# Shared expert of a macaron block: the gate's activation and its products rearranged

## The chip, the cores and the metric

The kernel runs on one core of a Trainium2 chip. The metric is the device time of one execution in microseconds (us). TensorE (PE in the profile, PEld for its weight loads), VectorE (DVE), ScalarE (ACT), GpSimd (POOL) and SyncE (SP, which only issues transfers here) each run a queue of their own in order and meet at semaphores.

## The reference, cut to what matters

The block is `x + 0.5 FFN(LN(x))`, then `x + Attn(LN(x))` (a spectral attention with a cumulative sum over tokens), then `x + 0.5 FFN(LN(x))` with the same weights, on 8192 tokens of 256 floats. One FFN is a mixture of experts:

```
shared_out = silu(xf @ sw1) * (xf @ sw3) @ sw2          # 256 -> 512 -> 256, all tokens
s = sigmoid(xf @ router_w.T)                            # 8 experts
top 2 of s + bias, gates = chosen s / their sum
routed_out = sum over the two experts of gate * gelu(xf @ ew1[e]) @ ew2[e]
```

Here silu(h) = h * sigmoid(h). Everything is float32.

## The kernel before, in words

Matrix products are kept near float32 by splitting each operand into a high part (rounded by an ACT copy) and a low part (the rest, a DVE subtraction, helper `low`, L1027), and adding three products (helper `three`, L733 to L735). Each FFN has a phase A and a phase B; the attention stands between the two FFNs. Layer 0 is the first FFN, layer 1 the second.

Phase A takes the tokens in 16 chunks of 512. Per chunk it normalises (ACT, tile `rows`, L573), transposes on PE (L758), splits the transposed rows (`xth` by ACT, `xtl` by DVE), computes the router's logits (PE L767, L768), transposes these (L777), takes the sigmoid of the router (ACT, `prob`, L563), chooses two experts (DVE, function `route`, from L1076), counts places in the experts' lists with a small product on PE (`ranks`, L784), works out the list slots (DVE, `places`, L1155), and has POOL scatter every row to the lists in DRAM (L452). Beside this runs the shared expert in four quarters m of 128 hidden columns: PE `hidden(m)` fills two banks of PSUM with h1 = x sw1 and h3 = x sw3; ACT writes an activation of h1 to `gate_u[m % 2]` (L539); DVE multiplies it there (L1162, L1164) into u; ACT copies the high part `uh` (`high_u`) and DVE subtracts the low part `ul` (`low_u`); when all four quarters are there, PE `down` multiplies with sw2 in two halves, and DVE adds that to X (L1227). `gate_u` and the PSUM banks have two places, so hidden(m + 2) on PE waits for u of quarter m, and the activation of quarter m + 2 waits for `ul` of quarter m.

The order of work is written out by hand, one function `step` per engine. PE: router of the next chunk, hidden(3) of this one, the logits' transposes, hidden(0) and hidden(1) of the next, ranks, the first half of down with the transposes of the chunk after next in its middle, hidden(2), the second half of down. ACT: `high_u` of quarters 0 and 1, the activation of quarter 2, a copy of the logits, `high_u(2)`, the activation of quarter 3, the router's sigmoid, `high_u(3)`, the next chunk's activation of quarter 0, `rows`, that of quarter 1, `xth`, and in layer 0 a piece of the expert weights. DVE: the two additions to X with LN statistics between them, `low_u(0)`, `low_u(1)`, products of quarter 2, `low_u(2)`, the sum of the logits' parts, products of quarter 3, `route`, `low_u(3)`, the next chunk's products of quarter 0, `places`, products of quarter 1, `xtl`, the gates (`gate`), and in layer 0 the low part of a piece of the expert weights (`ew_l`). Two steps stand in one turn of a loop; the first and the last ones are unrolled.

After the last chunk DVE also builds the table of blocks (`block_table`), and SP fills the tails of the lists (L350) and loads the first blocks (L362). Phase B runs 71 blocks of 256 listed rows through their expert: PE transposes a block (L893), ACT takes the gelu (L622).

ACT's functions are Copy, Identity and Square; Sigmoid (phase A), Gelu (phase B), and Sqrt, Ln and Exp in each step of the attention (L669, L687, L689). The compiler places a load of a function's table (ACT_TABLE_LOAD) where it finds one necessary.

Two waits of DVE within its own engine are counted: `ch.link` counts an instruction, and `ch.settle` waits until all counted ones have ended. `DVE_A` is the number of counted ones in one turn of the loop.

Of the kernel before, what the change touches and what calls it, by code (L numbers as in the profile page):

```python
# [26 lines left out]
ALU = mybir.AluOpType  # L27
ACT = mybir.ActivationFunctionType
# [24 lines left out]
NF = D // 2  # L53
HM = NF - 1

DVE_A, DVE_T, POOL_T, ACT_T = 86, 28, 16, 6


C_ID, C_TRI, C_ONE, C_RESE, C_RESJ = 0, 128, 256, 384, 416
# [67 lines left out]
def inside(c, n):  # L127
    return not isinstance(c, int) or 0 <= c < n


def atleast(eng, sem, value):

    if not isinstance(value, int) or value > 0:
        eng.wait_ge(sem, value)


def build(nc, x, wq, wk, wv, rw, rb, sw1, sw3, sw2, ew1, ew2, c_main, c_fwd, c_inv, c_tok, c_fill, c_sign, out):
    ctx = ExitStack()
    with ctx:
# [3 lines left out]
        def sem(name):  # L143
            return ctx.enter_context(nc.semaphore(name))
# [38 lines left out]
        def place(phase, name, shape, dt, at=None):  # L183
            size = int(np.prod(shape[1:])) * (2 if dt == BF16 else 4)
            if at is None:
                at = cursor.get(phase, 0)
                cursor[phase] = (at + size + 31) // 32 * 32
            where[name] = at
            assert at + size <= region_size, (phase, name, at + size, region_size)
            return nc.alloc_sbuf_tensor_at(f"{phase}_{name}", shape, dt, offset=region_at + at)  # L190
# [7 lines left out]
        gate_u = place("a", "gate_u", [P, 2, N], F32)  # L198
# [49 lines left out]
        bank = ctx.enter_context(nc.psum_tensor("bank", [P, 8, 512], F32))  # L248

        def apart(eng):  # L250
# [17 lines left out]
        s_rt, s_rout, s_lsum = sem("router_ps"), sem("router_out"), sem("logit_sum")  # L268
        s_logit, s_prob, s_mask, s_rank, s_slot = (sem("logits"), sem("prob_ok"), sem("mask_ok"), sem("rank_ps"),
                                                   sem("slots_ok"))  # L270
        s_hps, s_sig, s_u, s_uh, s_ul = sem("h_ps"), sem("sig_ok"), sem("u_ok"), sem("u_hi"), sem("u_lo")
        s_ops, s_xout, s_gated = sem("o_ps"), sem("x_out"), sem("gates_ok")
        s_scat = [sem("scattered0"), sem("scattered1")]

# [244 lines left out]
        def _(act):  # L519
            def copy(o, i):  # L520
                return act.activation(o, i, ACT.Copy)  # L521

            def shared_weights(layer, which=(1, 3, 2)):
                act.wait_ge(s_raw, 48 + 48 * layer)
                for w in which:
                    copy(SW[w, "h"][:], raw_sw[layer][w][:]).then_inc(s_whi, 1)

            def router_weights():
                act.wait_ge(s_rps, 1)
                copy(RW[:, :, 0, :], bank[:, 7, 0:KD * E].rearrange("p (k e) -> p k e", k=KD)).then_inc(s_whi, 1)  # L530

            def steps_a(layer):
                g0, v0 = CH * layer, 2 * CH * layer

                def sigmoid_gate(s, m):
                    n = s * M + (g0 * M + m)
                    act.wait_ge(s_hps, n + 1)
                    atleast(act, s_ul, n - 1)
                    act.activation(gate_u[:, m % 2, :], bank[:, 2 + 2 * (m % 2), :], ACT.Sigmoid).then_inc(s_sig, 1)  # L539

                def high_u(s, m):
                    n = s * M + (g0 * M + m)
                    act.wait_ge(s_u, n + 1)
                    if m == 0:
                        atleast(act, s_ops, s * 2 + 2 * g0)
                    copy(U["h"][:, m, :], gate_u[:, m % 2, :]).then_inc(s_uh, 1)

                def step(s, par, half):
                    now, nxt, far = inside(s, CH), inside(s + 1, CH), inside(s + 2, CH)
                    if now:  # L550
                        high_u(s, 0)
                        high_u(s, 1)
                        sigmoid_gate(s, 2)
                    if nxt:
                        act.wait_ge(s_rt, s + (g0 + 2))
                        atleast(act, s_logit, s + (g0 + 1))
                        copy(logit_t[:], bank[0:2 * E, 6, :]).then_inc(s_rout, 1)
                    if now:
                        high_u(s, 2)
                        sigmoid_gate(s, 3)  # L560
                    if nxt:
                        act.wait_ge(s_lsum, s + (g0 + 2))
                        act.activation(prob[:], prob[:], ACT.Sigmoid).then_inc(s_prob, 1)  # L563
                    if now:
                        high_u(s, 3)
                    if nxt:
                        sigmoid_gate(s + 1, 0)
                    if far:
                        act.wait_ge(s_rstd, s + (v0 + 3))
                        for h in range(2):  # L570
                            atleast(act, s_scat[h], s * 64 + 64 * (g0 + 1) if now else 64 * g0)
                        for j in range(J):
                            ins = act.activation(rows[:, par, j, 0:D],  # L573
                                                 X[:, bass.ds((s + 2) * J + j, 1), :].rearrange("p a d -> p (a d)"),
                                                 ACT.Identity, bias=shift[:, par, j:j + 1], scale=rstd[:, par, j:j + 1])
                        ins.then_inc(s_xn, 1)
                    if layer == 0 and isinstance(s, int) and s == -2:
                        router_weights()
                        shared_weights(0, (1,))
                    if nxt:  # L580
                        sigmoid_gate(s + 1, 1)
                    if far:
                        act.wait_ge(s_tps, s + (g0 + 3))
                        copy(XT["h"][:, par, :, :], bank[:, 0:2, :]).then_inc(s_xh, 1)
                    if layer == 0 and isinstance(s, int) and s == -2:
                        shared_weights(0, (3, 2))
                    if layer == 0 and now:
                        act.wait_ge(s_raw_e, s * 32 + 32)
                        copy(EW["h"][:, bass.ds(half, 1), par].rearrange("p a w n -> p (a w n)"),
                             raw_ew[:].rearrange("p w n -> p (w n)")).then_inc(s_ehi, 1)  # L590

                if layer:
                    act.wait_ge(s_wlo, 7)
                return step
# [427 lines left out]
        def _(dve):  # L1022
            ch = Tally(dve, s_dve)
# [31 lines left out]
            def steps_a(layer):  # L1055
# [102 lines left out]
                def hidden(s, m):  # L1158
                    n = s * M + (g0 * M + m)
                    gu = gate_u[:, m % 2, :]  # L1160
                    dve.wait_ge(s_sig, n + 1)
                    ch.link(dve.tensor_tensor(gu, gu, bank[:, 2 + 2 * (m % 2), :], ALU.mult))  # L1162
                    ch.settle()
                    dve.tensor_tensor(gu, gu, bank[:, 3 + 2 * (m % 2), :], ALU.mult).then_inc(s_u, 1)  # L1164

                def low_u(s, m):
# [52 lines left out]
                def step(s, par, half):  # L1219
# [22 lines left out]
                    if now:  # L1242
                        low_u(s, 0)
                        low_u(s, 1)
                        hidden(s, 2)
                        low_u(s, 2)
                    if nxt:
                        logits(s + 1)
                    if now:
                        hidden(s, 3)  # L1250
                        if isinstance(s, int) and s == CH - 1:
                            table_out()
# [4 lines left out]
                    if nxt:  # L1257
                        hidden(s + 1, 0)
                        places(s + 1, 1 - par)
                        if isinstance(s, int) and s + 2 == CH:  # L1260
                            expert_ends()
                        hidden(s + 1, 1)
# [227 lines left out]
```

## Time and profile before

| | us |
|---|---|
| median of 3 runs (lowest to highest) | 1515.59 (1515.16 to 1518.86) |
| the profiled execution | 1516.47 |
| its span, first to last instruction | 1514.6 |
| phase A, layer 0 and layer 1 | about 5 to 344 and 905 to 1244 |
| PE, DVE, ACT, POOL busy | 1406.3, 1274.0, 901.5, 802.7 |

The profiled execution lies within the three runs. An engine's busy time says how long it had an instruction in hand; matmuls overlap in the records, so that PE's busy time counts waits shorter than the overlap as busy. The time of a stage is read from the distance between equal instructions of consecutive steps, and what ended an engine's idle time stands in square brackets behind the instruction that follows it.

### The profile page before, as it was taken

Reading aid. Unit: us, or ns where it says so; the run is one execution under the profiler, and the core shown is the slowest. Engines: PE = TensorE matmul, PEld = TensorE weight load, DVE = VectorE, ACT = ScalarE, POOL = GpSimd, SP = SyncE. Lnnn points to the kernel's source line nnn. Section 1 sums busy time; section 2 is a strip of 40 time slices with the busy share of each in tenths; the row PEclk is TensorE's granted clock in tenths of the full one; section 3 lists DMA queues with packets and bytes.
Section 4 is the critical chain, followed back from the end, with each engine's and each line's share of the span. In section 5 each row is a group of like instructions: output and inputs, shape, how many; then the busy total and the mean of one; then the engine's idle time right before and its main releaser. Section 6 shows DMA issues by size and latency. Waiting matters only on the chain.

```text
span 1514.6 us, 34549 instructions
## 1 busy us (share of the span) xinstructions
PE 1406.3 (93%) x9592; PEld 1275.0 (84%) x9593; DVE 1274.0 (84%) x3464; ACT 901.5 (60%) x1409; POOL 802.7 (53%) x928
## 2 busy tenths in 40 slices
PE   5999999988999998899999877999999989999994
PEld 4888888878999998799988865888888879999994
DVE  6888888886799997588899877888888877799996
ACT  4444444436777775788887773444444427888882
POOL 2555555543766776444444333455555444776664
PEclk9999999998999999999999988999999999999997
DMA  4223333235678883100001010111111135698887
GB/s 140 91 96 101 102 106 106 75 98 157 185 228 232 231 241 125 46 1 1 0 28 56 0 42 29 48 54 57 57 54 53 54 122 149 198 271 265 267 279 231
DMA packets 108956, 177.01 MB, mean 117 GB/s; under 512 B 14528, under 2 KB 73800, under 8 KB 108488
## 3 DMA queue, kind: packets, MB, share of 16 engines
q1 hardware_dynamic: 82952, 104.16, 24.5%
q0 software_dynamic: 25920, 71.86, 12.7%
q8 instruction: 37, 0.61, 0.2%
q14 instruction: 47, 0.39, 0.1%
HBM read 95.75 MB, written 86.70 MB: 120 GB/s over the span
## 4 chain that ended last, share of the span: by engine, by line
PE 39%; DVE 37%; issue 12%; ACT 4%; DVEq 4%; DMA 2%; POOL 1%; SPq 0%; ACTq 0%; POOLq 0%
PE bank L733 10%; PE bank L734 10%; PE bank L735 10%; DVE a_gate_u L1162 4%; DVE b_yb L1323 3%; DVE st L1034 3%; DVE a_gate_u L1164 3%; DVE a_ul L1027 2%; PE bank L1000 2%; PE bank L893 2%; DVEq L1303 2%; DVE a_xtl L1027 2%; DVE X L1335 2%; DVE X L1398 2%; PE bank L981 1%
## 5 line engine op out<-in xcount | busy, mean ns | idle before, releaser
L464 POOL DMA_INDIRECT results<-b_yb,b_goal x284 | 331.2, 1166 | 184.6 <-issue 106.9
L452 POOL DMA_INDIRECT lists<-a_rows,a_slots x256 | 264.3, 1032 | 234.8 <-issue 140.7
L521 ACT ACTIVATE a_uh<-a_gate_u 128x512 fp32r<-128x512 f32 x128 | 77.4, 628 | 250.3 <-PE bank L735 177.4
L733 PE MATMUL bank<-b_xbth,b_w1h 128*128 128x256 f32 x568 | 171.4, 302 | 0.0
L733 PE MATMUL bank<-a_sw2h,a_uh 128*128 128x256 f32 x512 | 152.1, 297 | 18.9 <-DVE a_ul L1027 18.3
L734 PE MATMUL bank<-ew_l,b_hth 128*128 x568 | 161.1, 284 | 0.0
L735 PE MATMUL bank<-ew_h,b_htl 128*128 x568 | 160.9, 283 | 0.0
L735 PE MATMUL bank<-b_xbth,b_w1l 128*128 128x256 f32 x568 | 160.7, 283 | 0.0
L733 PE MATMUL bank<-ew_h,b_hth 128*128 x568 | 160.3, 282 | 0.0
L734 PE MATMUL bank<-b_xbtl,b_w1h 128*128 128x256 f32 x568 | 160.2, 282 | 0.0
L734 PE MATMUL bank<-a_sw2l,a_uh 128*128 128x256 f32 x512 | 146.6, 286 | 0.0
L735 PE MATMUL bank<-a_sw2h,a_ul 128*128 128x256 f32 x512 | 146.3, 286 | 0.0
L1027 DVE TENSOR_TENSOR b_htl<-b_hb,b_hth 128x512 fp32r<-128x512 f32 x142 | 97.3, 685 | 41.6 <-ACT b_hth L521 41.6
L521 ACT ACTIVATE b_xbth<-bank 128x512 fp32r<-128x512 f32 x142 | 84.9, 598 | 76.2 <-PE bank L893 75.0
L733 PE MATMUL bank<-t_wfh,t_xah 128*128 128x256 f32 x384 | 113.8, 296 | 12.3 <-DVE t_xal L1027 10.5
L1335 DVE SCALAR_TENSOR_TENSOR X<-b_yt,gates,X 128x256 f32 (+1 forms) x224 | 107.1, 480 | 18.1 <-DMA b_yt<-results 6.2
L733 PEld LDWEIGHTS bank<-a_sw2h,a_uh 128*128 128x128 f32 x512 | 99.6, 195 | 22.8 <-DVE a_ul L1027 17.2
L483 POOL TENSOR_TENSOR t_sq<-t_sq 128x508 f32<-128x508 f32 x32 | 46.3, 1446 | 134.0 <-ACT t_sq L658 123.6
L733 PE MATMUL bank<-a_xth,a_sw1h 128*128 128x512 f32 x256 | 107.1, 418 | 4.2 <-DVE a_gate_u L1164 4.2
L734 PE MATMUL bank<-t_wfl,t_xah 128*128 128x256 f32 x384 | 109.9, 286 | 0.0
L733 PEld LDWEIGHTS bank<-ew_h,b_hth 128*128 128x128 f32 x568 | 108.4, 191 | 0.3 <-issue 0.2
L733 PEld LDWEIGHTS bank<-b_xbth,b_w1h 128*128 128x128 f32 x568 | 108.3, 191 | 0.0
(214 smaller groups left out, 4544.2 us busy)
## 6 DMA issues: line engine op xcount, KB each, us to landing
b_xb<-lists SPq DMA_DIRECT2D x142, 264.0 KB
b_yt<-results SPq DMA_DIRECT2D x112, 256.0 KB
X<-in_L_attn_x SPq DMA_DIRECT2D x16, 512.0 KB, 4.1
out<-X SPq DMA_DIRECT2D x16, 512.0 KB
lists<-in_c_fill SPq DMA_DIRECT2D x24, 264.0 KB, 3.5
results<-b_yb,b_goal POOLq DMA_INDIRECT x284
w_raw_ew<-in_L_ffn_ew SPq DMA_DIRECT2D x32, 128.0 KB, 2.3
lists<-a_rows,a_slots POOLq DMA_INDIRECT x256, 2.4
```

The lines of the kernel that those rows point to most:

```text
L452: pool.indirect_dma_start(out=lists, out_offset=bass.IndirectOffsetOnAxis(ap=slots[:, q, k, j:j + 1], axis=0), in_=rows[:, q, j, :], in_of ...
L464: pool.indirect_dma_start(out=results, out_offset=bass.IndirectOffsetOnAxis(ap=goal[:, u, blk:blk + 1], axis=0), in_=YB[:, u % 4, blk, :], ...
L483: return pool.tensor_tensor(part[:, :, 1:NF], part[:, :, 1:NF], part[:, :, NF + 1:], ALU.add)
L521: return act.activation(o, i, ACT.Copy)
L733: pe.matmul(o, a("h"), b("h"), start=first, stop=False)
L734: pe.matmul(o, a("h"), b("l"), start=False, stop=False)
L735: return pe.matmul(o, a("l"), b("h"), start=False, stop=last)
L1027: return dve.tensor_tensor(o, v, h.bitcast(F32), ALU.subtract)
L1034: ch.link(dve.bn_stats(st[:, par, j, :], X[:, bass.ds(c * J + j, 1), :].rearrange("p a d -> p (a d)")))
L1162: ch.link(dve.tensor_tensor(gu, gu, bank[:, 2 + 2 * (m % 2), :], ALU.mult))
L1164: dve.tensor_tensor(gu, gu, bank[:, 3 + 2 * (m % 2), :], ALU.mult).then_inc(s_u, 1)
L1335: ins = dve.scalar_tensor_tensor(xt, YT[slot][:, k * D:(k + 1) * D], gates[:, k, bass.ds(t, 1)], xt, ALU.mult, ALU.add)
```

## The change

Sigmoid(h1) followed by two products, (sigmoid * h1) * h3, becomes Silu(h1) followed by one product, silu * h3. ACT's instruction keeps its shape and its operands. On DVE one of two products and the counted wait between them go. The router's sigmoid remains as it is. `DVE_A` falls by the eight counted instructions that one turn of two steps no longer has.

```diff
-DVE_A, DVE_T, POOL_T, ACT_T = 86, 28, 16, 6
+DVE_A, DVE_T, POOL_T, ACT_T = 78, 28, 16, 6
...
-                def sigmoid_gate(s, m):
+                def silu_gate(s, m):
                     n = s * M + (g0 * M + m)
                     act.wait_ge(s_hps, n + 1)
                     atleast(act, s_ul, n - 1)
-                    act.activation(gate_u[:, m % 2, :], bank[:, 2 + 2 * (m % 2), :], ACT.Sigmoid).then_inc(s_sig, 1)
+                    act.activation(gate_u[:, m % 2, :], bank[:, 2 + 2 * (m % 2), :], ACT.Silu).then_inc(s_silu, 1)
...
                 def hidden(s, m):
                     n = s * M + (g0 * M + m)
                     gu = gate_u[:, m % 2, :]
-                    dve.wait_ge(s_sig, n + 1)
-                    ch.link(dve.tensor_tensor(gu, gu, bank[:, 2 + 2 * (m % 2), :], ALU.mult))
-                    ch.settle()
+                    dve.wait_ge(s_silu, n + 1)
                     dve.tensor_tensor(gu, gu, bank[:, 3 + 2 * (m % 2), :], ALU.mult).then_inc(s_u, 1)
```

The other lines of the diff carry the new names through.

## Rows read from the trace of the kernel before

**Rows 1.** The page: engines (busy, share, instructions) and the chain by engine.
```profile
PE 1406.3 (93%) x9592; PEld 1275.0 (84%) x9593; DVE 1274.0 (84%) x3464; ACT 901.5 (60%) x1409; POOL 802.7 (53%) x928
...
PE 39%; DVE 37%; issue 12%; ACT 4%; DVEq 4%; DMA 2%; POOL 1%; SPq 0%; ACTq 0%; POOLq 0%
```
**Rows 2.** Two windows of 13 steps each: length, busy times, clock, DMA share, GB/s.
```profile
49.70:309.18 259.48, 254.39 (x1497) 211.88 (x1496) 232.15 (x812) 114.41 (x209) 140.57 (x178) 1.00 0.29 97
954.47:1209.47 255.00, 252.85 (x1497) 212.49 (x1496) 224.41 (x799) 108.21 (x195) 137.22 (x179) 1.00 0.15 55
```
**Rows 3.** Timeline of PE, one step of layer 1: start, duration, instruction.
```profile
1072.26 0.40 PE L733 MATMUL bank<-a_xth,a_sw1h 128*128 128x512 f32 x1
...
1081.33 0.39 PE L735 MATMUL bank<-a_xth,a_sw3l 128*128 128x512 f32 x1
...
1081.99 0.50 PE L733 MATMUL bank<-a_xth,a_sw1h 128*128 128x512 f32 x1
...
1087.89 0.39 PE L733 MATMUL bank<-a_sw2h,a_uh 128*128 128x256 f32 x1
...
1089.42 1.04 PE L758 MATMUL bank<-cst,a_rows 128*128 128x128 f32 x8
...
1091.72 0.40 PE L733 MATMUL bank<-a_xth,a_sw1h 128*128 128x512 f32 x1
```
**Rows 4.** Timeline of PE in a step of layer 0, at hidden(0).
```profile
159.49 0.50 PE L733 MATMUL bank<-a_xth,a_sw1h 128*128 128x512 f32 x1 [0.28 <-DVE a_gate_u L1164]
```
**Rows 5.** Timeline of DVE in the step of rows 3.
```profile
1080.31 0.69 DVE L1162 TENSOR_TENSOR a_gate_u<-a_gate_u,bank 128x512 f32<-128x512 f32 x1
1081.03 0.69 DVE L1164 TENSOR_TENSOR a_gate_u<-a_gate_u,bank 128x512 f32<-128x512 f32 x1
...
1084.47 0.18 DVE L1076 TENSOR_TENSOR a_small<-a_prob,bias_r 128x32 f32<-128x32 f32 x1
...
1087.17 0.66 DVE L1027 TENSOR_TENSOR a_ul<-a_gate_u,a_uh 128x512 fp32r<-128x512 f32 x1
...
1090.47 0.17 DVE L1155 CAST a_slots<-a_small 128x8 int32<-128x8 f32 x1
```
**Rows 6.** Timeline of ACT in the step of rows 3.
```profile
1082.29 0.58 ACT L539 ACTIVATE a_gate_u<-bank 128x512 f32<-128x512 f32 x1
1083.27 0.23 ACT L563 ACTIVATE a_prob<-a_prob 128x32 f32<-128x32 f32 x1 [0.40 <-DVE a_prob L1070]
...
1086.88 2.08 ACT L573 ACTIVATE a_rows<-X,shift,rstd 128x256 f32 x4 [1.13 <-DMA lists<-a_rows,a_slots]
```
**Rows 7.** The tile gate_u: count, duration in ns (min/median/max), first and last start.
```profile
L1162 DVE TENSOR_TENSOR a_gate_u<-a_gate_u,bank x128: 668/680/690, 25.8 to 1240.8; 128x512 f32<-128x512 f32 x128
```
**Rows 8.** Groups of ACT by line (busy us, mean ns, idle before).
```profile
L687 ACT ACT_TABLE_LOAD x17 | 21.8, 1283 | 0.3
...
L563 ACT ACT_TABLE_LOAD x2 | 2.6, 1283 | 0.0
```
**Rows 9.** Timeline of ACT in the attention: copy, table load, activation.
```profile
754.19 1.02 ACT L521 ACTIVATE t_xah<-bank 128x1024 fp32r<-128x1024 f32 x1 [1.81 <-PE bank L868]
755.23 1.28 ACT L687 ACT_TABLE_LOAD   x1
756.53 1.16 ACT L687 ACTIVATE t_rb<-t_rb,fft_eps 128x1032 f32<-128x1032 f32 x1
```
**Rows 10.** Timeline of PE where down of the last chunk starts, layers 0 and 1.
```profile
344.03 0.58 PE L733 MATMUL bank<-a_sw2h,a_uh 128*128 128x256 f32 x1 [7.71 <-DVE a_ul L1027]
...
1243.63 0.58 PE L733 MATMUL bank<-a_sw2h,a_uh 128*128 128x256 f32 x1 [7.01 <-DVE a_ul L1027]
```
**Rows 11.** Waits of SP, 325 to 350 us: in total, times, longest.
```profile
SPq L315 <- DVE ew_l L1027: 17.7, 1, 17.7
```
**Rows 12.** Timeline of PE's weight loads at the first blocks of layer 0's phase B.
```profile
354.86 0.42 PEld L893 LDWEIGHTS bank<-cst,b_xb 128*128 128x128 f32 x4 [1.03 <-DMA b_xb<-lists]
```
**Rows 13.** Timeline of ACT, the first chunk of layer 0.
```profile
25.21 0.60 ACT L539 ACTIVATE a_gate_u<-bank 128x512 f32<-128x512 f32 x1 [2.51 <-PE bank L735]
```

More of the change, by code:

```diff
@@ L270, in build @@
                                                    sem("slots_ok"))
-        s_hps, s_sig, s_u, s_uh, s_ul = sem("h_ps"), sem("sig_ok"), sem("u_ok"), sem("u_hi"), sem("u_lo")
+        s_hps, s_silu, s_u, s_uh, s_ul = sem("h_ps"), sem("sig_ok"), sem("u_ok"), sem("u_hi"), sem("u_lo")
         s_ops, s_xout, s_gated = sem("o_ps"), sem("x_out"), sem("gates_ok")
@@ L552, in step @@
                         high_u(s, 1)
-                        sigmoid_gate(s, 2)
+                        silu_gate(s, 2)
                     if nxt:
@@ L559, in step @@
                         high_u(s, 2)
-                        sigmoid_gate(s, 3)
+                        silu_gate(s, 3)
                     if nxt:
@@ L566, in step @@
                     if nxt:
-                        sigmoid_gate(s + 1, 0)
+                        silu_gate(s + 1, 0)
                     if far:
@@ L580, in step @@
                     if nxt:
-                        sigmoid_gate(s + 1, 1)
+                        silu_gate(s + 1, 1)
                     if far:
```

## The prediction

> **What bounds the kernel now.** I read the page first, for the engines and the chain of waits, then windows over the two phases A, then the timelines of PE, DVE and ACT side by side for one step of each layer, and last the two ends of each phase. The page puts PE at 93% and DVE at 84% of the span, ACT at 60%; the chain that ended last goes almost as often through DVE (37%) as through PE (39%) [rows 1]. These are averages, and the change touches phase A alone, so the question is what ends last there.
>
> Thirteen steps take 259.48 us in layer 0 and 255.00 us in layer 1 [rows 2], 19.96 and 19.62 us a step, with the same matmuls (1497 records in both windows, PE clock 1.00). What PE needs by itself is seen in a step of layer 1 in which no wait ended late: from hidden(2) to the next hidden(2) it is 1091.72 - 1072.26 = 19.46 us [rows 3]. So PE waits about 0.50 us a step in layer 0 and 0.16 us in layer 1. For whom, a step of layer 0 shows: hidden(0) starts 0.28 us late behind the second product of quarter 2 (L1164) [rows 4]. DVE is busy for 232.15 of 259.48 us [rows 2], 17.9 us a step, runs nearly without a gap, and holds PE up by its order. In layer 1 it is as busy less the low part of an expert piece, and its lead is thin: the low part of u that `down` needs ends at 1087.17 + 0.66 = 1087.83, and down starts at 1087.89 [rows 3, 5].
>
> **The change, part by part.** One product goes for each of 128 quarters, 680 ns each [rows 7], 87 us of DVE's busy time. With the counted wait behind it the distance from the first product to the second is 1081.03 - 1080.31 = 0.72 us [rows 5]; four of these a step are 2.9 us. As PE is the slower of the two with that gone (17.9 - 2.9 = 15.0 against 19.46 us), the saving isn't worth 87 us but PE's waits.
>
> ACT's 128 activations keep operands and size; I cost Silu like the Sigmoid that it replaces, 0.58 us [rows 6]. The new thing on ACT is that two functions now alternate: the router's Sigmoid stands behind the activation of quarter 3, and that of quarter 0 follows. The trace shows no Silu. Of the functions that it does show, Ln, which always comes after another such function, loads a table in each of its 17 calls, and Sigmoid only twice in 32, where nothing but Copy and Identity stands between its calls [rows 8]. A switch costs ACT a load of 1283 ns and hardly more: in the attention a copy ends at 755.21, the load starts at 755.23, and the activation at 756.53 [rows 9], 1.32 us from the one's end to the other's start; I take 1.3 us. Bounds: nothing, if both functions lie in one table as Copy and Identity lie in all; and two loads in a row, 2.57 us. I take one load, two switches a step, 2 x 32 x 1.3 = 83 us of ACT. ACT has the room (114.41 of 259.48 us busy [rows 2]); what counts is where they stand.
>
> First switch, before the router's Sigmoid. u of quarter 2 comes 0.72 us earlier, `high_u(2)` with it, and the activation of quarter 3 is then late by PE alone: the last matmul of hidden(3) ends at 1081.33 + 0.39 = 1081.72 [rows 3], so it can run at about 1081.8 instead of 1082.29 and ends at 1082.4. The load runs to 1083.7, the Sigmoid starts there instead of 1083.27 [rows 6] and ends at 1083.95. Yet `route` starts no later: today DVE gets to it at 1084.47, 0.97 us after the Sigmoid's end, since two products of quarter 3 stand in front. So route starts at about 1084.0, 0.5 us earlier, and the last low part ends at 1087.3, where PE wants it at 1087.89. The slack grows from nothing to 0.5 us. Second switch, before quarter 0 of the next chunk: the load ends near 1086.3, the Silu near 1086.9; next on ACT is `rows`, which today waits to 1086.88 for scatters [rows 6], and ends 0.46 us before the transposes at 1089.42 need it [rows 3]. The list slots come at about 1089.4 instead of 1090.47 [rows 5] (0.5 from route, 0.72 from the product of quarter 0), so the scatters end earlier too: what hid the wait hides the load.
>
> The Trainium skill speaks against this change: "ScalarE: Activation LUTs", What ACT_TABLE_LOAD costs, gives 1283 ns for a load and as an extra about 1380 ns for a drain, 2.66 us a switch. The 1283 ns agree to the digit with rows 8; of a drain rows 9 leave no room. By the page's price the switch would eat the slack of 0.5 us and 0.9 us more, and the time would be some 1531 us.
>
> With 0.5 us of slack PE runs at 19.46 us a step in both layers: 514.48 - 26 x 19.46 = 8.5 us gained, 6.5 of them in layer 0.
>
> The last chunk of each layer has DVE in a row to the end, and PE waits 7.71 and 7.01 us for the last low part [rows 10]. Four products fewer in this run make it 2.9 us earlier. But the first blocks of phase B have to arrive too. In layer 0 PE waits for the third one already [rows 12], and SP's transfers ahead of it start when DVE has done a piece of expert weights [rows 11], which comes earlier by route's 0.4 and two products, 1.8 us; I take 1.8. In layer 1 the lists' scatters start earlier by 0.4 + 0.72 = 1.1 us; between 1.1 and 2.9 I take 2.0, as no wait for a block shows there. Together 3.8 us.
>
> The first chunk has no such cover: the load of quarter 0's Silu stands in the open behind PE's hidden(0) (ACT idle 2.51 us for it [rows 13]), and the rows and transposes of the next chunk behind it. That costs up to 1.3 us; the products saved in the chunk give 0.72 twice back. I take 0 for both layers, with 1.3 either way.
>
> Sum: 8.5 + 3.8 = 12.3 us off the profiled execution's 1516.47 (span 1514.6 and 1.9 around it), 1504.2. The median of the runs is 0.9 us below that execution: 1503 us.
>
> **The rivals.**
> No load at all: the two functions share a table. For it: Copy and Identity load nothing. Against it: Sqrt, Ln, Exp, Sigmoid and Gelu each have one of their own here. Then the starts gain 1.1 us each, and the ends 0.8 us each, as route starts another 0.8 us sooner: 16.1 us off, 1499.5.
>
> Layer 1 keeps its 19.62: every second step there is longer, and if that is the edge of PE's own loop, layer 0 can't get below that figure either: 13 x 0.34 = 4.4 and 3.8 at the ends, 1507.4. For it: one step in two, as a loop of two would have it. Against it: the lead of DVE is so thin in rows 3 and 5 that its own loop's edge would explain it.
>
> The switch turns the change against itself, on the other side: a switch costs more than one load, and the router's Sigmoid, in front of route, of the last low part and of down, makes PE wait in each step. It begins at 1.3 + 0.5 = 1.8 us a switch; 26 steps pay what is above it, and two starts and two ends all above 1.3. At 2.14 us nothing is left of the gain; at two loads in a row, 2.57 us, it is 26 x 0.77 + 4 x 1.27 - 12.3 = 12.8 us slower, 1528. For it: ACT is in order, and route waits for nothing else. Against it: each of the 17 calls of Ln takes a single load [rows 8].
>
> **How the numbers follow.** My forecast 0.57, no loads 0.14, layer 1's floor 0.13, the dear switch 0.16, of which 0.06 with a price between 1.8 and 2.3 us that ends near no change. What a measurement can tell from no change is 0.3%, 4.5 us; up to 1511 is faster. From the forecast and the floor 0.04 fall into no change, when the ends give nothing and the steps half. Faster 0.80, same 0.10, slower 0.10. The range goes from 1496 (no loads, and 19.35 us a step) to 1512 (the forecast's gain cut to a third); 0.15 is left out, nearly all of it above.
>
> **What would show it.** Table loads on ACT: 64 more than before, one right behind the activation of quarter 3, one before that of quarter 0; none in the first rival. The distance between hidden(2) of consecutive steps: 19.5 us in both layers, 19.6 by the floor, 20 and more by the dear switch, then with PE waiting for the low part of u at down, or for the ranks. DVE busy some 87 us less, with gaps. PE's waits before the last down: 5 us instead of 7. I am wrong if the steps of layer 0 stay at 19.96 with DVE idle in them, or if PE waits at the transposes for `rows`.

## The result and the profile after

The changed kernel takes 1496.34 us (median of 4 runs, 1495.61 to 1497.21), beside 1515.38 us before (1515.12 to 1518.86): a ratio of 0.987, 95% interval 0.985 to 0.989, faster by 19.0 us. The forecast was a gain of 12.3 us, to 1503. The profiled execution took 1497.21 us, its span is 1495.4 us, 19.2 less than before.

The page of the changed kernel: span, busy time by engine, and the chain that ended last by engine.

```profile
span 1495.4 us, 34403 instructions
...
PE 1398.3 (94%) x9592; PEld 1274.1 (85%) x9593; DVE 1195.6 (80%) x3336; ACT 979.1 (65%) x1471; POOL 782.7 (52%) x928
...
PE 66%; DVE 15%; issue 7%; DMA 3%; DVEq 3%; ACT 3%; SPq 1%; POOL 1%; ACTq 0%; POOLq 0%
```

Against [rows 1] DVE has 78.4 us and 128 instructions less (the products that went add up to 87.7 us; the busy time falls by less, as DVE's records overlap in places). ACT has 77.6 us and 62 instructions more, the table loads. What ends last has changed: DVE's share of the chain has gone from 37% to 15% and PE's from 39% to 66%.

The windows that answer to [rows 2], over the same 13 steps (they start and end 0.14 to 0.17 us ahead of a hidden(2)): length, busy times, clock, DMA share, GB/s.

```profile
48.48:298.85 250.37, 250.37 (x1497) 212.01 (x1496) 199.89 (x760) 146.79 (x235) 130.58 (x178) 1.00 0.30 101
942.10:1192.22 250.12, 250.12 (x1497) 211.88 (x1497) 193.06 (x747) 140.72 (x221) 128.60 (x179) 1.00 0.16 56
```

Length and PE's busy time are now one number: PE's records leave no gap in either window. From hidden(2) to hidden(2) it is 250.39 and 250.12 us, a step of 19.26 and 19.24 us, almost alike in the two layers. DVE has 50 to 57 us to spare in each window.

One step of layer 1, ACT, from the activation of quarter 3 on (answers to [rows 6]).

```profile
1067.21 0.60 ACT L539 ACTIVATE a_gate_u<-bank 128x512 f32<-128x512 f32 x1 [0.18 <-PE bank L735]
1067.82 1.28 ACT L563 ACT_TABLE_LOAD   x1
1069.12 0.23 ACT L563 ACTIVATE a_prob<-a_prob 128x32 f32<-128x32 f32 x1
1069.25 0.62 ACT L521 ACTIVATE a_uh<-a_gate_u 128x512 fp32r<-128x512 f32 x1
1070.58 1.28 ACT L539 ACT_TABLE_LOAD   x1 [0.71 <-PE bank L735]
1071.88 0.60 ACT L539 ACTIVATE a_gate_u<-bank 128x512 f32<-128x512 f32 x1
1072.37 2.07 ACT L573 ACTIVATE a_rows<-X,shift,rstd 128x256 f32 x4
```

And DVE in the same step (answers to [rows 5]).

```profile
1069.38 0.22 DVE L1076 TENSOR_TENSOR a_small<-a_prob,bias_r 128x32 f32<-128x32 f32 x1 [0.86 <-ACT a_prob L563]
...
1072.09 0.67 DVE L1027 TENSOR_TENSOR a_ul<-a_gate_u,a_uh 128x512 fp32r<-128x512 f32 x1
```

The two table loads of a step stand where the forecast put them. The first occupies ACT from 1067.82, the router's sigmoid follows at 1069.12, and route, which used to wait behind DVE's own products, now waits 0.86 us for that sigmoid. The low part of u ends at 1072.09 + 0.67 = 1072.76, and PE starts down at 1073.13: 0.37 us of slack, where 0.5 was forecast. Behind the second load, `rows` starts the moment that ACT is free; its wait of 1.13 us [rows 6] is gone, and the load stands in its place.

Where the 19.2 us came from, by equal instructions in both traces (the ranks' first matmul of chunks 1 and 15 of each layer, the first transposes of the attention, of layer 1 and of its phase B, the end of the span):

| stretch | forecast | measured | landmark at its end, before and after |
|---|---|---|---|
| start of layer 0, to the ranks of chunk 1 | 0 | 1.22 | 45.79, 44.57 |
| steps of layer 0, to the ranks of chunk 15 | 6.5 | 8.97 | 324.54, 314.35 |
| end and phase B of layer 0, to the attention | 1.8 | 0.39 | 599.45, 588.87 |
| attention | 0 | 0.35 | 913.12, 902.19 |
| start of layer 1 | 0 | 1.18 | 950.21, 938.10 |
| steps of layer 1 | 2.0 | 4.98 | 1224.81, 1207.72 |
| end of layer 1, to the first block | 2.0 | 2.03 | 1251.15, 1232.03 |
| phase B of layer 1 and the rest | 0 | 0.08 | span 1514.6, 1495.4 |
| sum | 12.3 | 19.2 | |

The steps gave 14.0 us instead of 8.5, and that is the larger part of the difference. The rows of 0.39 and 0.35 us say little by themselves. Over the twelve traces of this document it takes 272.3 to 277.2 us from the ranks of chunk 15 of layer 0 to the attention, and from there to layer 1, a stretch that no edit touches, 310.6 to 315.4 us; two executions of the changed kernel have 274.5 and 277.2 in the first of these stretches.

### The profile page after: what moved, and what is told of

The parts are those of the page before. It is cut to its first block, busy times and chain, and to the rows that moved or that the text cites. A ratio compares the mean times of both kernels' runs of the same rounds, so it can differ in the third digit from the quotient of the medians.

```text
span 1495.4 us, 34403 instructions
## 1 busy us (share of the span) xinstructions
PE 1398.3 (94%) x9592; PEld 1274.1 (85%) x9593; DVE 1195.6 (80%) x3336; ACT 979.1 (65%) x1471; POOL 782.7 (52%) x928
## 4 chain that ended last, share of the span: by engine, by line
PE 66%; DVE 15%; issue 7%; DMA 3%; DVEq 3%; ACT 3%; SPq 1%; POOL 1%; ACTq 0%; POOLq 0%
PE bank L733 18%; PE bank L734 17%; PE bank L735 17%; DVE b_yb L1321 3%; PE bank L1000 2%; PE bank L893 2%; PE bank L758 2%; DVE X L1333 2%; DVEq L1301 2%; DVE X L1396 2%; PE bank L981 1%; DMA b_xb<-lists 1%; PE bank L983 1%; PE bank L767 1%; DVE b_htl L1027 1%
## 5 line engine op out<-in xcount | busy, mean ns | idle before, releaser
L452 POOL DMA_INDIRECT lists<-a_rows,a_slots x256 | 257.3, 1005 | 238.7 <-issue 147.6
L734 PEld LDWEIGHTS bank<-b_xbtl,b_w1h 128*128 128x128 f32 x568 | 108.8, 192 | 0.0
```

The lines of the kernel that those rows point to most:

```text
L452: pool.indirect_dma_start(out=lists, out_offset=bass.IndirectOffsetOnAxis(ap=slots[:, q, k, j:j + 1], axis=0), in_=rows[:, q, j, :], in_of ...
L734: pe.matmul(o, a("h"), b("l"), start=False, stop=False)
```

## The experiments

My theory when I wrote the first four: the products on DVE made the steps long, the loads cost nothing because they stand in slack, and the steps can't go below what PE needs. The rivals: the loads take part of the gain, or a step has yet another bound. The kernel before ran on the same chip beside each set. Where no window is shown, a step in this section is the mean of the 13 distances between the ranks of chunk 1 and those of chunk 14; by it the kernel before has 19.93 and 19.64 us, the changed kernel 19.27 and 19.26.

**The loads taken away, one product kept.**

```diff
-                    act.activation(gate_u[...], bank[...], ACT.Silu)
+                    act.activation(gate_u[...], bank[...], ACT.Sigmoid)
```

> The changed kernel with Sigmoid in place of Silu and still one product: DVE does what it does after the change, and ScalarE has one function less, so that no table is switched. The product with h1 is left out of the computation. Theory (DVE's order held PE up, the 64 loads are hidden behind ACT's idle time): steps of 19.24 us in both layers as after the change, no load beside the old ones, time 1494 to 1496.5; at most 1 us is won at each end of phase A, where route comes earlier. Rival (the loads eat a part of the gain in each step): steps shorter than 19.24 us by 0.1 us or more, time under 1492.

1495.91 us (1495.75 to 1498.2), ratio 0.987 (0.985 to 0.989): the changed kernel's own figure. Both of the functions are now one, and the group of L539's loads is gone from its trace. Its steps are 19.25 and 19.24 us.

**The loads added, both products kept.** The kernel before with Silu in place of the gate's Sigmoid.

```diff
-                    act.activation(gate_u[...], bank[...], ACT.Sigmoid)
+                    act.activation(gate_u[...], bank[...], ACT.Silu)
```

> The kernel before with Silu in place of Sigmoid, both products kept: the loads alone, without DVE's relief. The result is h1 times too much in the shared expert. Theory: route is reached by DVE only at 0.97 us behind the router's Sigmoid, and the load moves that Sigmoid by about as much, so the steps stay at 19.96 and 19.62 us within 0.1, the time at 1514 to 1519. Rival (the loads cost what they last, or part of it, in each step): 32 x 0.3 us or more on top, time over 1524.

1515.78 us (1512.74 to 1517.97), ratio 0.9993 (0.9983 to 1.0003); steps of 19.93 and 19.64 us, as before. Groups of ACT in this trace (busy us, mean ns, idle before):

```profile
L563 ACT ACT_TABLE_LOAD x32 | 41.1, 1283 | 0.6
L539 ACT ACT_TABLE_LOAD x32 | 41.1, 1283 | 0.7
```

Together these two kernels bound the loads: 62 more of them than before, 80 us of ACT's time, cost no more than runs differ by. With both products they are 0.4 us to the better (1515.78 beside 1516.20 on that chip), with one product 0.4 us to the worse, between two chips; a second measurement of the changed kernel, below, is 3 us above the first. Of the three things the change does, the product, which goes with its counted wait, is what the 19 us come from.

**One product in two of the four quarters**, without loads; the other two quarters keep both products. Which two differs.

```diff
-DVE_A, DVE_T, POOL_T, ACT_T = 86, 28, 16, 6
+DVE_A, DVE_T, POOL_T, ACT_T = 82, 28, 16, 6
...
-                    ch.link(dve.tensor_tensor(gu, gu, bank[:, 2 + 2 * (m % 2), :], ALU.mult))
-                    ch.settle()
+                    if m < 2:      # the other kernel: m >= 2
+                        ch.link(dve.tensor_tensor(gu, gu, bank[:, 2 + 2 * (m % 2), :], ALU.mult))
+                        ch.settle()
```

> The kernel before (Sigmoid, no switches) with one product in quarters 2 and 3 and two in quarters 0 and 1; the product with h1 is left out in the two. Theory (PE waits for u of quarter 2 at hidden(0) and for the low part of quarter 3 at down, both right behind these products): all of the steps' gain, 19.24 to 19.28 us in both layers, and 1.4 us less at each end: 1497 to 1500. Rival (DVE's whole load counts, not its place): half of the gain, 19.6 us in layer 0, 19.4 in layer 1, time about 1506.

1497.51 us, ratio 0.988 (0.986 to 0.990). Its steps are 19.24 us in both layers, and PE's records leave no gap in them.

> The mirror image: one product in quarters 0 and 1, two in quarters 2 and 3, Sigmoid, no switches; the product with h1 is left out in the two. Theory: DVE has time again and is punctual at its second addition to X in both layers, but from there to down it has the same chain as before the change, whose last low part came 0.2 us after PE was ready in the step that I took for free of waits. So steps of 19.46 us in both layers, the floor that the prediction used, and 1502 to 1505. Rival (DVE's whole load counts): the same as with quarters 2 and 3, about 1506 or 1498 in both.

1507.19 us, ratio 0.994 (0.992 to 0.996), 2 us above what was expected. Its steps are 19.64 us in layer 0 and 19.46 in layer 1, where they alternate between 19.36 and 19.60. The rival that only DVE's whole load counts falls, as the two kernels differ by 9.7 us. Waits of PE, 60 to 310 us (layer 0): in total, times, longest. In the kernel before:

```profile
PE bank L733 <- DVE a_gate_u L1164: 2.5, 11, 0.3
PE bank L733 <- DVE a_ul L1027: 2.4, 11, 0.3
```

In this one, there and from 950 to 1200 us (layer 1):

```profile
PE bank L733 <- DVE a_ul L1027: 2.0, 10, 0.3
...
PE bank L733 <- DVE a_ul L1027: 0.8, 4, 0.2
```

So half of the change, in the right quarters, brings the whole gain within the noise: DVE can do two products of 0.68 us more in each step, those of quarters 0 and 1, before PE notices. The products of quarters 2 and 3 stand ahead of route and of the last low part, on which PE waits at down; those of quarters 0 and 1 shorten DVE's turn and free hidden(0), whose wait (L1164) is gone from the list, but leave the one at down.

**No product at all.** Is 19.24 us PE's own need?

```diff
-                    act.activation(gate_u[...], bank[...], ACT.Silu)
+                    act.activation(gate_u[...], bank[...], ACT.Sigmoid)
...
-                    dve.tensor_tensor(gu, gu, bank[:, 3 + 2 * (m % 2), :], ALU.mult).then_inc(s_u, 1)
+                    dve.sem_inc(s_u, 1)
```

> Both products are left out, so the hidden values aren't gated: DVE only signals that ACT's Sigmoid of the gate is done. No table is switched, and DVE has 2.7 us a step less than in the changed kernel. My theory, that a step of 19.24 us is PE's own need and DVE ends nothing in it any more: the step distances stay at 19.23 to 19.25 us in both layers, and only the starts and ends of the phases A, where DVE works in a row, can gain, 0.7 to 2.7 us each: 1487 to 1495 us. The rival, that PE still waits for DVE somewhere inside each step: the steps fall below 19.2 us, and with 0.2 us or more in each of 26 the time goes below 1485 us.

1496.27 us (1495.34 to 1497.21), ratio 0.987 (0.985 to 0.989). Two windows over its 13 steps (the first starts 0.41 us ahead of hidden(2) and ends 0.17 ahead of it):

```profile
48.02:298.38 250.36, 250.36 (x1499) 212.12 (x1499) 168.73 (x708) 114.33 (x210) 131.98 (x178) 1.00 0.30 101
942.30:1192.40 250.10, 250.10 (x1497) 211.86 (x1497) 161.65 (x695) 107.63 (x195) 133.13 (x178) 1.00 0.16 57
```

DVE has 31 us less to do in each window than in the changed kernel. From hidden(2) to hidden(2) the 13 steps take 250.12 us in both layers (48.43 to 298.55 and 942.24 to 1192.36), in the changed kernel 250.39 and 250.12. So 19.24 is PE's own figure, to some hundredths. The 0.27 us that the changed kernel takes longer in layer 0 are for the most part waits at down, which starts 0.21 and 0.19 us behind the first matmul of the ranks in chunks 5 and 9, and 0.09 in the others. They come with the loads, though why in these chunks isn't shown: layer 0's 13 steps take 250.1 us in the four kernels without loads whose quarters 2 and 3 have one product or none, 250.4 and 250.7 in two executions of the changed kernel.

The starts and ends, where I expected 0.7 to 2.7 us each, gave nothing to the time that can be told from noise. The starts are the changed kernel's (16.96 and 20.31 us from the ranks of chunk 0 to those of chunk 1, against 16.98 and 20.25). At the end of layer 0 PE's wait ahead of the last down falls once more, to 2.20 us, but the first block of phase B then isn't there:

```profile
327.77 0.38 PE L733 MATMUL bank<-a_sw2h,a_uh 128*128 128x256 f32 x1 [2.20 <-DVE a_ul L1027]
...
338.70 1.08 PE L893 MATMUL bank<-cst,b_xb 128*128 128x128 f32 x4 [4.93 <-DMA b_xb<-lists]
```

Counted from the ranks of chunk 15 that block comes 0.23 us earlier than in the changed kernel. In layer 1 it comes 1.62 us earlier, but the attention, which the edit doesn't touch, took 2.1 us longer in this execution.

**More work ahead of the router's sigmoid.** How much slack is there, and what does a dear switch cost? Three kernels put something on ACT between the activation of quarter 3 and the sigmoid of the changed kernel: one copy of 8 columns, three copies of 5 columns, or an Exp of 8 columns, whose function needs one more table. The added lines shift the line numbers of these kernels by one to three.

```diff
+        filler = sb("filler", [P, 8], F32)
...
+                        copy(filler[:], cst[:, 0:8])
                         act.wait_ge(s_lsum, s + (g0 + 2))
                         act.activation(prob[:], prob[:], ACT.Sigmoid).then_inc(s_prob, 1)
```

> The changed kernel with one more copy of 8 columns on ACT, about 0.2 us, between the activation of quarter 3 and the router's sigmoid; it does nothing else. In the changed kernel the low part of u ends 0.37 us before down starts. If that distance is real slack, 0.2 us more in front of the sigmoid costs nothing: steps of 19.24 us, 1495.5 to 1498 us. If it isn't (down has to be asked for earlier, or another wait sits there), each step pays about 0.2 us: 26 x 0.2 and the ends, 1501 to 1503 us.

1496.4 us (1494.86 to 1500.21), ratio 0.988 (0.986 to 0.990): no change, and the steps are the changed kernel's, 19.27 and 19.26 us.

> As the kernel with one copy, with three copies of 5 columns in a row, about 0.5 to 0.6 us in front of the router's sigmoid. That is more than the 0.37 us of slack: each step should pay 0.13 to 0.25 us, 3 to 6 us over 26 steps, and starts and ends up to 0.5 us each: 1499 to 1505 us, with steps of 19.37 to 19.5 us. If nothing behind the sigmoid is on PE's path, 1496 us and 19.24.

1497.27 us (1494.47 to 1498.04), ratio 0.987 (0.986 to 0.989): steps of 19.29 and 19.25 us, so my 3 to 6 us didn't come. The timeline of ACT shows why:

```profile
1068.37 0.60 ACT L540 ACTIVATE a_gate_u<-bank 128x512 f32<-128x512 f32 x1
1068.86 0.39 ACT L522 ACTIVATE filler<-cst 128x5 f32<-128x5 f32 x3
1069.25 1.28 ACT L566 ACT_TABLE_LOAD   x1
```

The three copies take 0.39 us together, not three times the 0.196 us of one, and the first starts 0.11 us before the activation ahead of it ends, which a table load doesn't do. The load is therefore only 0.28 us later than right behind that activation, inside the slack: in layer 1 the low part ends 0.09 to 0.15 us before down, and down starts 0.09 us behind the ranks as ever, but for chunk 1. (From hidden(2) to hidden(2) those steps are 19.21 us, 0.03 below the figure that I called PE's own.) In layer 0 the edge shows: in six of the 13 steps down is late by 0.01 to 0.17 us. The Trainium skill, "ScalarE: Activation LUTs", What ACT_TABLE_LOAD costs, has activations in a row overlap by about 93 ns; three of 0.196 us then make 0.40 by estimate, which the trace's 0.39 agrees with.

> As the kernel with one copy, but an Exp of 8 columns stands there, so that one more table load (1.28 us) and the Exp (about 0.2 us) come ahead of the router's sigmoid: the dear switch of the prediction, made by hand. With 0.37 us of slack each of 26 steps pays about 1.1 us, 29 us, and the two starts and ends up to 1.5 us each: 1522 to 1532 us, steps near 20.35 us, slower than the kernel before. If ACT's switch is off PE's path: 1496 us. If Exp shares a table with one of its neighbours, the load count stays at 64 and it is the kernel with one copy.

1532.06 us (1530.59 to 1532.52), ratio 1.0105 (1.009 to 1.012), slower than the kernel before, with steps of 20.43 and 20.45 us. Timeline of ACT in one of its steps:

```profile
1072.73 0.60 ACT L540 ACTIVATE a_gate_u<-bank 128x512 f32<-128x512 f32 x1
1073.35 1.28 ACT L563 ACT_TABLE_LOAD   x1
1074.64 0.21 ACT L563 ACTIVATE filler<-cst 128x8 f32<-128x8 f32 x1
1074.86 1.28 ACT L565 ACT_TABLE_LOAD   x1
1076.15 0.23 ACT L565 ACTIVATE a_prob<-a_prob 128x32 f32<-128x32 f32 x1
```

and of PE, where the ranks and down wait for it:

```profile
1079.25 0.19 PE L786 MATMUL bank<-a_inc_b,tri_b 128*128 128x32 bf16 x1 [0.52 <-DVE a_inc_b L1103]
...
1079.91 0.38 PE L735 MATMUL bank<-a_sw2h,a_uh 128*128 128x256 f32 x1 [0.43 <-DVE a_ul L1029]
```

The added load and its Exp take 1074.86 - 1073.35 = 1.51 us; less the 0.37 us of slack that is 1.14, and a step got 1.16 longer in layer 0 (20.43 against 19.27) and 1.19 in layer 1 (20.45 against 19.26). The little that is left over has a reason in the traces: a down that has to wait starts 0.05 to 0.14 us behind the low part's end here and in the kernel before, so that not all of the 0.37 us can be used. The price of a switch, the slack and the path through the router's sigmoid, route and down thus hold together, and the rival of the dear switch was a real one: one more load at that place and the change would have been a loss. By the Trainium skill's 2.66 us a switch (the same section) two switches would by estimate put 5.3 us between the activation of quarter 3 and the sigmoid; here it is 1076.15 - 1073.33 = 2.82 us, with the Exp between them, and the measurement decides. The 1283 ns of its load agree with the trace, and of the drain it shows nothing.

**The router's sigmoid by Tanh.** If Tanh lies in Silu's table, the loads go and everything is still computed.

```diff
-                        act.activation(prob[:], prob[:], ACT.Sigmoid).then_inc(s_prob, 1)
+                        act.activation(prob[:], prob[:], ACT.Tanh, scale=0.5).then_inc(s_prob, 1)
...
-                    ch.link(dve.tensor_tensor(sel, prob[:], bias_r[:], ALU.add))
+                    ch.link(dve.scalar_tensor_tensor(sel, prob[:], 0.5, bias_r[:], ALU.mult, ALU.add))
...
-                        ch.link(dve.tensor_tensor(prod2[:, k], pick2[:, k], prob[:], ALU.mult))
+                        ch.link(dve.scalar_tensor_tensor(prod2[:, k], prob[:], 1.0, pick2[:, k], ALU.add, ALU.mult))
```

> The changed kernel with the router's sigmoid as 0.5 tanh(0.5 x) + 0.5 (the halves go into VectorE's two instructions that read it: the bias is the same for all experts up to the constant, which changes no order, and the gates are normalised). If Tanh and Silu lie in one table, the 64 loads go and all is computed that the reference asks for. The loads cost PE nothing inside the steps, so what is left is the ends and starts: between nothing and 1.5 us faster than the changed kernel beside it, 1494.5 to 1497 us. If Tanh has a table of its own, the count of loads stays at 64 and so does the time.

> The changed kernel itself, as the standard for the next one on the same chip: 1495.5 to 1497.5 us.

Tanh and Silu do share a table. Of the loads of a step none is left, only one for each layer:

```profile
L539 ACT ACT_TABLE_LOAD x2 | 2.6, 1283 | 0.0
```

The time is 1496.12 us (1494.26 to 1497.59), ratio 0.987 (0.985 to 0.988), beside 1499.15 for the changed kernel on that chip (1497.76 to 1499.99), ratio 0.988 (0.987 to 0.990). On that chip the runs of the two don't overlap, but the intervals of the ratios do, and the changed kernel had 1496.34 in its first measurement; whether this version is faster stays open. What the two traces show at the places where the loads stand is small: steps of layer 0 of 19.26 against 19.30 us (13 x 0.04), the ends 0.73 and 0.37 us shorter, the second step of layer 1 0.27 shorter, some 1.9 us of the 4.4 by which the spans differ (1493.5 and 1497.9).

## Why the prediction was off

The direction was right, and so was the place of the gain: it isn't the 87 us of products but PE's waits inside the steps. What failed is the size of those waits, and two smaller terms. Point by point:

*The steps, where it failed.* The forecast sized PE's own need at 19.46 us, from a step of layer 1 "in which no wait ended late". PE needs 19.24. That term was wrong by 0.22 us, and 26 x 0.22 = 5.7 us is most of the 6.9 that the sum lacks: PE waited 0.70 and 0.38 us a step in layers 0 and 1, not 0.50 and 0.16. The step did contain a wait, and the rows that were quoted for it show it. In the trace of before, the ranks' matmuls of that step stand as

```profile
1087.59 0.19 PE L784 MATMUL bank<-a_inc_b,tri_b 128*128 128x32 bf16 x1
...
1087.66 0.17 PE L788 MATMUL bank<-a_inc_b,ones_b 128*128 128x8 bf16 x1
```

with down behind them at 1087.89 [rows 3]; in the changed kernel they stand as

```profile
1073.04 0.19 PE L784 MATMUL bank<-a_inc_b,tri_b 128*128 128x32 bf16 x1
...
1073.11 0.17 PE L788 MATMUL bank<-a_inc_b,ones_b 128*128 128x8 bf16 x1
1073.13 0.36 PE L733 MATMUL bank<-a_sw2h,a_uh 128*128 128x256 f32 x1
```

From the first of the ranks to down it was 0.30 us and is 0.09. The difference, 0.21, is a wait for the low part of u. No bracket names it, because the records of the ranks overlap it: the last of them is drawn to 1087.83. What gives it away is that down started 0.06 us after the low part ended, at 1087.83 [rows 5]. The prediction had that number, and called it a thin lead. In the windows of before down starts 0.06 or 0.14 us behind the low part's end in every step, in the changed kernel 0.3 to 0.4 us behind it in all but three; an instruction that starts right behind its producer in step after step has waited for it. Over the steps of the two windows of before the distance from the ranks to down runs from 0.13 to 0.51 us. How long it is where the data lay ready stands in before too: 0.09, in chunk 1 of layer 0.

Taken over all neighbouring pairs of PE's matmuls, before less after, the 9.1 us of layer 0's 13 steps are 4.2 from the ranks to down, 3.3 from the transposes of the logits (L777) to hidden(0), 1.2 between the first matmuls that follow hidden(0)'s start, and some tenths of noise; the 4.9 us of layer 1 are 3.1, 1.1 and 0.4. The list of waits of before names 4.9 us in layer 0 (the two lines shown above) and 2.0 in layer 1 at these two places, half or less of what there was to gain. The two kernels with a product less in two quarters show the same places: with quarters 0 and 1, hidden(0) starts without delay in all but two steps (0.34 to 0.36 us behind the first of the transposes), while the distance at down stays between 0.12 and 0.52 us in the steps of both windows; with quarters 2 and 3 it is 0.09 in every step.

The reading that DVE "runs nearly without a gap" was generous too: 259.48 - 232.15 = 27.3 us of layer 0's window it had nothing in hand, 2.1 us a step. It held PE up by its order all the same, as the two kernels with half of the change show.

*The rival of a floor in layer 1* (19.62 us for every step there) fell: it was DVE's own edge, as the argument against it said.

*The loads.* Place, length and price came as forecast: 64 of 1283 ns, two of which were there before (62 more, not 64 more), and 1.31 us from the end of the activation of quarter 3 to the start of the sigmoid in every step. So both rivals on the price fell, the free switch and the dear one. The slack at down is 0.37 instead of 0.5. The cover that was named for the second load, the wait of `rows` for the scatters, did hide it.

*The starts, forecast at 0, gave 2.4 us.* From the ranks of chunk 0 to those of chunk 1 it is 17.83 and 21.23 us before, 16.98 and 20.25 after. Without the loads it is 16.97 and 20.27, and with the loads and both products 17.79 and 21.24. So 0.85 and 0.98 us are the products', and the loads cost nothing here either, where the forecast had let the two cancel. The reason is in ACT's timeline of layer 0's first chunk, which answers to [rows 13]:

```profile
22.56 0.23 ACT L563 ACTIVATE a_prob<-a_prob 128x32 f32<-128x32 f32 x1 [2.14 <-DVE a_prob L1070]
22.80 1.28 ACT L539 ACT_TABLE_LOAD   x1
25.06 0.60 ACT L539 ACTIVATE a_gate_u<-bank 128x512 f32<-128x512 f32 x1 [0.97 <-PE bank L735]
```

The load ran right behind the sigmoid, before hidden(0) was ready, and ACT went on waiting 0.97 us after it. The forecast had taken it to stand behind that wait. The trace of before shows such a load already, ahead of the first sigmoid and of its wait for DVE:

```profile
19.05 1.28 ACT L563 ACT_TABLE_LOAD   x1
22.47 0.23 ACT L563 ACTIVATE a_prob<-a_prob 128x32 f32<-128x32 f32 x1 [2.13 <-DVE a_prob L1070]
```

The remaining 0.2 to 0.4 us of each start lie ahead of chunk 0's ranks, which come between 27.1 and 28.6 us in these kernels with no order that I could name.

*The ends.* PE's wait ahead of the last down fell from 7.71 and 7.01 [rows 10] to

```profile
330.63 0.58 PE L733 MATMUL bank<-a_sw2h,a_uh 128*128 128x256 f32 x1 [4.58 <-DVE a_ul L1027]
...
1223.60 0.58 PE L733 MATMUL bank<-a_sw2h,a_uh 128*128 128x256 f32 x1 [4.19 <-DVE a_ul L1027]
```

3.1 and 2.8 us less, where four products were put at 2.9. In layer 1 2.03 us of it remained (2.0 forecast). That it came so close is luck: from the ranks of chunk 15 to the first block it is 26.35 us before, 24.31 in this execution and 23.51 in the second measurement of the changed kernel. In layer 0 phase B took most of it back. Counted from the ranks of chunk 15, the first block comes 2.80 us earlier than before, the third 2.4, the fourth 0.95, the attention 0.39. The second block waits 1.14 us and the third 0.96 us for its transfer, as PE's weight loads show (0.65 and 1.03 before; answers to [rows 12]).

```profile
340.93 0.42 PEld L893 LDWEIGHTS bank<-cst,b_xb 128*128 128x128 f32 x4 [1.14 <-DMA b_xb<-lists]
342.31 0.71 PEld L893 LDWEIGHTS bank<-cst,b_xb 128*128 128x128 f32 x4 [0.96 <-DMA b_xb<-lists]
```

1.8 us was forecast, and 0.4 is left at the attention. The blocks' transfers do bound the first block of layer 0, as the kernel without products shows: PE's wait ahead of down is 2.4 us shorter there than in the changed kernel, the first block 0.23 us earlier. Whether they also explain the rest stays open. The kernel with one product and no loads reaches the attention 2.6 us earlier than the kernel before, the changed kernel in its second measurement 2.3 us later, both counted from the ranks of chunk 15.

## What to carry to other kernels

Before a step counts as free of waits, look at each instruction that starts right behind its producer's end (0.06 or 0.14 us here): overlapped records hide such a wait from the busy time and from the list of waits, and the distance between two neighbouring instructions, set against the same pair where the data lay ready, shows it. A table load on ScalarE is 1.3 us in a row on a queue that runs in order, so its price is what of it exceeds the slack of whoever waits behind it; here it was nothing that the times show for 62 of them and 35 us for 30 more in one place, each with an Exp behind it. Once the engine that set the pace is ahead, more speed on it is worth little: here half of the products removed brought as much, within the noise, as all of them.

## What was unexpected of the hardware

Whether two functions share a table couldn't be told from their mathematics here: Silu and Sigmoid need a load of 1283 ns at each change, Silu and Tanh none (2 loads in place of 64). A load can run before the wait of the activation that it belongs to is over: in the changed kernel at 22.80 us, and in a step at 1067.82, where the router's logits on DVE (L1070) ended only at 1067.89. In other places it stands behind a wait (1070.58, 0.71 us for PE); what decides between the two wasn't tried.
